# Input gains on the activations, query norms as four stacked products with transposes, a last item in halves, and a new written order, in a two-layer attention kernel

## The chip, the cores and the metric

The kernel runs on the 8 cores of one Trainium2 chip. Each core takes 4 of the 32 batch items and runs the whole program on them; the cores exchange nothing. The metric is the device time in microseconds (us) of the slowest core.

## What is computed

Two attention blocks follow each other, each added to x (32 items of 128 rows by 512 features). Cut to what matters:

```python
# block 0 (L0) and block 1 (L1), 16 heads of 64, one shared key and value head, plus one null key/value
xn = layernorm(x) * g_in                       # gain per feature
q  = xn @ Wq                                   # 512 -> 16 heads x 64
k, v = split(xn @ Wkv)                         # 512 -> 64 + 64
# block 1 only: q = q / |q| * q_scale;  k = k / |k| * k_scale, per head
sim  = q @ concat(null_k, k).T * scale + bias  # causal and key mask
out  = softmax(sim) @ concat(null_v, v)
x    = x + layernorm(out @ Wo) * g_out
# block 1's bias comes from a small network over relative positions (w0, w1, w2)
```

## The kernel before

A core has four items in each of two layers; the program counts them n = 0 to 7 (n = 4 to 7 is layer 1) and works on pairs s = 0 to 3 where a weight can serve two items. A pair's 256 rows are the moving side of the projections; the heads are taken in four groups g = 0 to 3 of four heads.

All products of rounded operands are made in three passes: each operand is split into a high part in the fast 32-bit format (fp32r) and a low part, and high x high, high x low and low x high are added up. ScalarE makes the high part, VectorE the low part. This holds for the weights (`weights`, tiles `wq_h`, `wq_l`), for the normalised x (`split_x`, tiles `xt_h`, `xt_l`) and for the attention output (`split_o`). The gain g_in is multiplied into the weights, by a per-partition scale.

TensorE's steps are `transpose_x(n)`, `project_queries(s, g, r)` (12 matmuls of 256 columns, r is a half of a group), `project_keys_values(s)`, `scores(n, g)`, `transpose_p(n, g)`, `attend(n, half)` (the attention product) and `output(n, c)` (3 matmuls of 512 columns for one of 8 chunks). `idle(k)` is k transposes of a constant, `net_positions` the first product of the bias network. `scores(n, g)` of layer 1 is followed on VectorE by `add(n, g)`, which multiplies by the query's inverse norm `q_rnorm`, adds the masked bias `bias_g` and takes the maximum; then ScalarE makes the exponentials (`exps`), VectorE the inverse of their sum (`sums`), GpSimd the product with it (`normalise`), and TensorE transposes the result. A score bank (`bank_s`) is shared by groups g and g + 2, so `scores(n, g)` waits until `add` of the group two before has read it.

The query norms of layer 1 take four steps for each group: ScalarE squares the projection (`copy_queries`, tile `q_squares`), TensorE sums over a head's 64 features (`query_norms(s, g)`, four products with two columns of ones, L1471), VectorE clamps from below (`clamp_query_norms`), and GpSimd raises to the power -1/2 (`query_norms` on GpSimd, L544, 8 elements in each of 128 partitions). GpSimd does the same for the two layer norms (`x_deviation`, `y_deviation`), after it has added epsilon.

Nothing is scheduled at run time. Each engine carries out its steps in the order in which the kernel writes them, one list for each engine at the end of its block, and waits at each step on counting semaphores:

```python
            project_queries(2, 3, 1)
            query_norms(2, 2)
            scores(4, 1)
            scores(4, 2)
            transpose_x(7)
```

A step that waits holds up all that stands behind it in its engine's list. Between the layers there is a dependence across all engines: `output(3, 7)` ends item 3 of layer 0, whose layer norm gives x of item 7 (`y_stats`, `y_center`, `y_finish`, `x_stats`, `x_normalise` on VectorE), and `transpose_x(7)` and `split_x(7)` must be over before pair 3's first projection.

## Time and profile before

| | |
|---|---|
| median of 3 runs | 188.44 us (188.05 to 188.63) |
| the profiled execution | 187.25 us, its slowest core's span 185.4 us |
| TensorE busy | 177.0 us, 95% of the span |
| VectorE, ScalarE, GpSimd busy | 131.1, 119.4 and 104.4 us |
| spans of the eight cores | 183.5 to 185.4 us |
| mean granted TensorE clock of the eight cores | 0.975 to 1.000 of full speed |

The span goes from the first to the last instruction of a core; 1.85 us of the profiled execution lie around it. "Busy" counts the time in which an engine's own instructions run. The chain of waits follows the work that ended last back from the end; where it names TensorE for long stretches, that engine went from one instruction to the next without waiting.

### The profile page before, as it was taken

The numbers are of one execution on the slowest core, as the hardware profiler recorded it, in microseconds if no ns is written. First come the engines' busy times: TensorE is split into PE (matmuls) and PEld (weight loads), VectorE is DVE, ScalarE is ACT, GpSimd is POOL, SyncE is SP. The second block draws the span as 40 slices with busy tenths as digits, with TensorE's granted clock in tenths as the row PEclk, the third lists the DMA queues.
The fourth block names the chain that finished last, engine by engine and source line by source line (L and its number), as shares of the span: only waits on it lengthen the run. The fifth ranks groups of instructions, "written<-read, shape, count | busy, mean of one in ns | idle before, by whom it ended". The sixth has DMA issues, their size and how long they took to land.

```text
span 185.4 us, 3831 instructions; the slowest of 8 cores (183.5 to 185.4 us)
## 1 busy us (share of the span) xinstructions
PE 177.0 (95%) x1108; PEld 157.2 (85%) x1108; DVE 131.1 (71%) x464; ACT 119.4 (64%) x414; POOL 104.4 (56%) x194
## 2 busy tenths in 40 slices
PE   6699999999999999999999999999999999999980
PEld 6569998699998888888998899999998888888860
DVE  4776758869428696699749598949697399475354
ACT  3471948687998568664984445796788566776200
POOL 1309077888166469723063379857897977564101
PEclk9958999999999999999999999999999999999997
DMA  4999999800004746860000000000000000100111
GB/s 136 249 308 349 321 328 343 284 15 0 0 4 53 94 75 133 214 244 0 0 5 0 0 2 4 0 2 4 0 2 4 2 0 0 41 16 4 57 57 57
DMA packets 7847, 15.77 MB, mean 85 GB/s; under 512 B 1938, under 2 KB 4370, under 8 KB 7188
## 3 DMA queue, kind: packets, MB, share of 16 engines
q1 hardware_dynamic: 7684, 15.28, 28.8%
q10 hardware_dynamic: 144, 0.26, 0.4%
q8 instruction: 9, 0.15, 0.3%
q14 instruction: 10, 0.08, 0.1%
HBM read 13.70 MB, written 1.84 MB: 84 GB/s over the span
## 4 chain that ended last, share of the span: by engine, by line
PE 93%; DMA 2%; DVE 2%; POOL 1%; POOLq 0%; issue 0%
PE bank_q L1392 25%; PE bank_y L1555 21%; PE bank_s L1512 12%; PE bank_o L1392 11%; PE bank_p L1521 6%; PE bank_t L1392 4%; PE bank_q L1471 3%; PE bank_q L1555 3%; PE bank_y L1392 2%; DMA x_all<-in_x 2%; PE bank_t L1438 2%; PE bank_o L1405 1%; PE bank_p L1400 1%; PE bank_y L1438 1%; PE bank_t L1490 0%; DVE x_all L1187 0%
## 5 line engine op out<-in xcount | busy, mean ns | idle before, releaser
L756 ACT ACTIVATE p_raw<-s_sb,neg_m 128x66 f32<-128x66 f32 (+1 forms) x128 | 46.4, 369 | 7.7 <-DVE neg_m L1149 4.2
L1392 PE MATMUL bank_q<-xt_h,wq_h 128*128 128x256 f32 x128 | 37.8, 295 | 0.0
L517 POOL TENSOR_TENSOR p_sb<-p_raw,rden 128x256 f32<-128x256 f32 x32 | 21.9, 684 | 27.2 <-DVE rden L1156 22.9
L1392 PE MATMUL bank_q<-xt_l,wq_h 128*128 128x256 f32 x128 | 36.2, 282 | 0.0
L1392 PE MATMUL bank_q<-xt_h,wq_l 128*128 128x256 f32 x128 | 36.1, 282 | 0.0
L508 POOL TENSOR_TENSOR bias_g<-bias,mask_row 128x260 f32<-128x260 f32 x32 | 22.5, 704 | 12.3 <-issue 5.4
L1512 PE MATMUL bank_s<-kt,qt 128*128 128x132 f32 (+1 forms) x128 | 26.6, 331 | 0.0
L1555 PE MATMUL bank_y<-wo_h,ot_h 128*128 128x512 f32 x56 | 25.3, 452 | 0.0
L1512 PEld LDWEIGHTS bank_s<-kt,qt 128*128 128x128 f32 x128 | 22.6, 189 | 3.2 <-issue 0.4
L764 ACT ACTIVATE pt<-bank_p 128x384 f32<-128x384 f32 x32 | 15.6, 486 | 15.0 <-PE bank_p L1521 14.9
L1392 PEld LDWEIGHTS bank_q<-xt_h,wq_h 128*128 128x128 f32 x128 | 24.5, 192 | 0.3 <-DVE xt_l L1068 0.2
L1392 PEld LDWEIGHTS bank_q<-xt_l,wq_h 128*128 128x128 f32 x128 | 24.6, 192 | 0.1
L756 ACT ACTIVATION_READ_ACCUMULATOR p_raw<-s_sb,neg_m 128x1 f32 x128 | 24.6, 192 | 0.0
L1392 PEld LDWEIGHTS bank_q<-xt_h,wq_l 128*128 128x128 f32 x128 | 24.4, 191 | 0.0
L1392 PE MATMUL bank_o<-pt,v 128*128 128x256 f32 x96 | 23.5, 381 | 0.0
L1555 PE MATMUL bank_y<-wo_h,ot_l 128*128 128x512 f32 x56 | 22.1, 395 | 0.0
L1555 PE MATMUL bank_y<-wo_l,ot_h 128*128 128x512 f32 x56 | 22.1, 395 | 0.0
L1392 PEld LDWEIGHTS bank_o<-pt,v 128*128 128x128 f32 x96 | 17.4, 190 | 2.1
L682 ACT ACTIVATE wq_h<-raw,cols_sb 128x256 fp32r<-128x256 f32 (+1 forms) x40 | 16.2, 482 | 4.6 <-DMA raw<-in_wkv 4.3
L980 DVE SCALAR_TENSOR_TENSOR wq_l<-raw,cols_sb,wq_h 128x256 fp32r<-128x256 f32 (+1 forms) x40 | 15.9, 462 | 2.6 <-ACT wq_h L682 2.5
L1143 DVE SCALAR_TENSOR_TENSOR s_sb<-bank_s,q_rnorm,bias_g 128x130 f32<-128x130 f32 (+1 forms) x64 | 15.9, 311 | 2.3 <-POOL bias_g L509 1.5
L1140 DVE CUSTOM_DVE_ANT_0 s_sb<-bank_s,bias_g 128x130 f32<-128x130 f32 (+1 forms) x64 | 12.7, 253 | 5.7 <-POOL bias_g L509 2.7
(125 smaller groups left out, 367.9 us busy)
## 6 DMA issues: line engine op xcount, KB each, us to landing
raw<-in_wq SPq DMA_DIRECT2D x8, 512.0 KB, 10.6
wo_raw<-in_wo SPq DMA_DIRECT2D x4, 1024.0 KB, 12.9
w_sb<-in_w SPq DMA_DIRECT2D x1, 1024.0 KB, 13.4
out_x<-x_all SPq DMA_DIRECT2D x4, 256.0 KB, 2.0
bias<-in_bias SPq DMA_DIRECT2D x1, 784.0 KB, 10.4
x_all<-in_x SPq DMA_DIRECT2D x3, 256.0 KB, 13.4
bias_table<-net SPq DMA_DIRECT2D x1, 768.0 KB, 10.3
raw<-in_wkv SPq DMA_DIRECT2D x2, 256.0 KB, 6.5
```

Of the source, the lines that this page charges most:

```text
L508: pool.tensor_tensor(low_blocks(to), low_blocks(of), row.unsqueeze(1).broadcast_to([P, 2, LOW]), ALU.add)
L517: pool.tensor_tensor(to[:, 0:2 * P].rearrange("p (e j) -> p e j", e=2), low_blocks(of)[:, :, 2:LOW], r[:, 0:2, :].broadcast_to([P, 2, P]), ...
L682: act.activation(wq_h[:, c, cols], raw_group(g)[:, c, :], ACT.Copy, scale=g_in_sb[:, layer, c:c + 1])\
L756: last = act.activation(p_raw[:, g % 2, lo:hi], s_sb[:, g % 2, lo:hi], ACT.Exp, bias=neg_m[:, h:h + 1], scale=-1.0 if layer_of(n) == 0 els ...
L764: act.activation(pt[:, g, :], bank_p[:, 0:PW], ACT.Copy).then_inc(pt_ready[g], 1)
L980: dve.scalar_tensor_tensor(out=wq_l[:, c, cols], in0=raw_group(g)[:, c, :], scalar=g_in_sb[:, layer, c:c + 1], in1=wq_h[:, c, cols].bitcas ...
L1140: last = dve.tensor_tensor_reduce(out=to, in0=of, in1=b, scale=-1.0, scalar=MOST, op0=ALU.add, op1=ALU.min, accum_out=neg_m[:, h:h + 1])
L1143: last = dve.scalar_tensor_tensor(out=to, in0=of, scalar=q_rnorm[:, slot_of(n), h:h + 1], in1=b, op0=ALU.mult, op1=ALU.add)
L1392: last = pe.matmul(to, a, b, start=(k == 0), stop=(k == len(passes) - 1))
L1512: last = pe.matmul(to, qt[:, k, g, u, :], kt[:, k, :, 0:seen], start=True, stop=True)
L1521: last = pe.transpose(bank_p[:, cols], p_sb[:, g % 2, cols], ident[:, :])
L1555: last = pe.matmul(bank_of_y(n)[:, :], a[:, c, :], b, start=(c == 0 and k == 0), stop=(c == OC - 1 and k == 2))
```

## The change

It has five parts. (1) The gain g_in is multiplied into x when it is copied from PSUM: `split_x` is four instructions of 128 columns on ScalarE and four on VectorE in place of one of 512 each, and `weights` is one instruction for a group (the first group of layer 0 in two halves) in place of four. The low part of layer 0's key and value weights moves to GpSimd (`first_key_weights`). (2) The query norms of a pair are taken for all four groups at once: four products that have the ones as 32 weights columns and the 512 squares as moving columns, each written to its own 32 partitions of a bank; then a copy to SBUF, four transposes, one clamp step in two halves, and GpSimd's power for one item at a time, 16 elements in a partition. (3) The output of the last item is made in two feature halves in banks of their own, with halves of its layer norm and of its store. (4) Epsilon is added on VectorE instead of GpSimd, x of item 1 is loaded from SyncE's queue instead of ScalarE's, and `idle` has 24, 4 and 10 transposes instead of 20, 4 and 6. (5) The lists of all four compute engines are written in another order. The attention product stays as it is.

```diff
             def query_norms(s, a):
+                pool.wait_ge(q_clamp, 2 * (s - 2) + a + 1)
+                pool.wait_ge(s_ready[3], 2 * s)
+                pool.tensor_tensor(q_rnorm[:, a, :], q_clamped[:, a, :], minus_half[:, :], ALU.pow).then_inc(q_rnorm_ready, 1)
...
             def weights(layer, g):
-                for c in range(KC):
-                    act.activation(wq_h[:, c, cols], raw_group(g)[:, c, :], ACT.Copy, scale=g_in_sb[:, layer, c:c + 1])\
-                        .then_inc(w_h_ready, 1)
+                for cols, raw_cols in parts_of(layer, g):
+                    act.activation(wq_h[:, :, cols], raw_group(g)[:, :, raw_cols], ACT.Copy).then_inc(w_h_ready, 1)
...
             def split_x(n):
-                act.activation(xt_h[:, :, cols], bank_of_x(n)[:, :].rearrange("p (c t) -> p c t", c=KC), ACT.Copy)\
-                    .then_inc(xt_h_ready, 1)
+                act.wait_ge(columns_loaded, 16)
+                for c in range(KC):
+                    act.activation(xt_h[:, c, cols], bank_of_x(n)[:, c * P:(c + 1) * P], ACT.Copy,
+                                   scale=g_in_sb[:, layer_of(n), c:c + 1]).then_inc(xt_h_ready, 1)
...
+            def copy_query_norms(s):
+                act.wait_ge(q_norm_psum, s - 1)
+                act.activation(q_sums, bank_q[0][:, :].rearrange("p (a u t) -> p a u t", a=2, u=2), ACT.Copy)\
+                    .then_inc(q_sums_copied, 1)
...
-                dve.tensor_tensor(xt_l[:, :, cols], bank_of_x(n)[:, :].rearrange("p (c t) -> p c t", c=KC),
-                                  xt_h[:, :, cols].bitcast(F32), ALU.subtract).then_inc(xt_ready, 1)
+                for c in range(KC):
+                    dve.wait_ge(xt_h_ready, KC * n + KC)
+                    last = dve.scalar_tensor_tensor(out=xt_l[:, c, cols], in0=bank_of_x(n)[:, c * P:(c + 1) * P],
+                                                    scalar=g_in_sb[:, layer_of(n), c:c + 1],
+                                                    in1=xt_h[:, c, cols].bitcast(F32), op0=ALU.mult, op1=ALU.subtract)
+                last.then_inc(xt_ready, 1)
...
+            def clamp_query_norms(s):
+                dve.wait_ge(q_norm_transposed, s - 1)
+                wait(dve, q_rnorm_ready, 2 * (s - 2))
+                sums = bank_q[0][:, :].rearrange("p (a u g j) -> p a u g j", a=2, u=2, g=G)
+                for a in range(2):
+                    heads = q_clamped[:, a, :].rearrange("p (g u e) -> p g u e", g=G, u=2)
+                    for u in range(2):
+                        last = dve.tensor_scalar(heads[:, :, 1 - u, :], sums[:, a, u, :, 0:2], TINY, None, ALU.max)
+                    last.then_inc(q_clamp, 1)
...
             def add(n, g):
-                    dve.wait_ge(q_rnorm_ready, group_index(pair_of(n), g) + 1)
+                    dve.wait_ge(q_rnorm_ready, n - B + 1)
...
-            def query_norms(s, g):
-                for a in range(2):
-                    for u in range(2):
-                        at = HG * a + 2 * (1 - u)
-                        last = pe.matmul(bank_q[g % 2][:, at:at + 2], q_squares[:, a, u, :], head_ones[:, :], start=True, stop=True)
+            def query_norms(s):
+                pe.wait_ge(q_squared, G * (s - 1))
+                for g in range(G):
+                    last = pe.matmul(bank_q[0][g * QUADRANT:(g + 1) * QUADRANT, :], head_ones[:, :],
+                                     q_squares[:, g, :, :, :].rearrange("p a u t -> p (a u t)"), start=True, stop=True)
+                last.then_inc(q_norm_psum, 1)
+            def transpose_query_norms(s):
+                pe.wait_ge(q_sums_copied, s - 1)
+                for k in range(4):
+                    last = pe.transpose(bank_q[0][:, k * P:(k + 1) * P], q_sums[:, k // 2, k % 2, :], ident[:, :])
+                last.then_inc(q_norm_transposed, 1)
...
+            def output_last(c, h):
+                pe.wait_ge(ot_ready[2 * c // OC], N)
+                hi, lo = wo_chunk(LAYERS - 1, c)
+                for k, (a, b) in enumerate(((ot_h, hi), (ot_h, lo), (ot_l, hi))):
+                    last = pe.matmul(last_y(h), a[:, c, :], b[:, feature_half(h)], start=(c == 0 and k == 0),
+                                     stop=(c == OC - 1 and k == 2))
```

The written order is shown at two places, both where the program passes from layer 0 to layer 1.

TensorE before, from the end of `project_queries(2, 3, 1)` (L1392): L1471 is `query_norms`, L1512 `scores` (bank_s0 for groups 0 and 2, bank_s1 for 1 and 3), L1438 `transpose_x(7)`, L1521 `transpose_p(4, 0)`, and the L1392 row with bank_t is pair 3's key and value projection.

```order
L1392 MATMUL bank_q1<-xt_h,wq_l 128x4x64
L1471 MATMUL bank_q0<-head_ones,q_squares 128x2 [waits g_ready2,q_squared,head_ones_ready]
...
L1512 MATMUL bank_s1<-kt,qt 128x260 [waits null_col,s_ready3,kt_ready,g_ready1]
...
L1512 MATMUL bank_s0<-kt,qt 128x260 [waits null_col,s_ready0,kt_ready,g_ready2]
...
L1438 MATMUL bank_t<-ident,xn 128x128 [waits kt_ready,xt_ready,v_ready_of_pair,xn_ready]
...
L1471 MATMUL bank_q1<-head_ones,q_squares 128x2 [waits g_ready3,q_squared,head_ones_ready]
...
L1521 MATMUL bank_p<-ident,p_sb 128x128 [waits pt_ready3,p_ready0]
...
L1512 MATMUL bank_s1<-kt,qt 128x260 [waits null_col,s_ready1,kt_ready,g_ready3]
...
L1392 MATMUL bank_t<-xt_h,wq_h 128x256 [waits w_ready,xt_ready]
```

TensorE of the changed kernel at the same place, from the end of `project_queries(2, 3, 1)` (L1470): the two L1516 steps are `transpose_x(6)` and `transpose_x(7)`, L1549 is `query_norms(2)`, L1557 `transpose_query_norms(2)`, L1598 `scores` of groups 0, 1 and 2 of item 4, and the L1470 row with its waits is `project_queries(3, 0, 0)`.

```order
L1470 MATMUL bank_q1<-xt_h,wq_l 128x4x64
L1516 MATMUL bank_t<-ident,xn 128x128 [waits kt_ready,v_ready_of_pair,xn_ready]
...
L1549 MATMUL bank_q0<-raw,head_ones 32x512 [waits g_ready2,q_squared,head_ones_ready]
...
L1516 MATMUL bank_t<-ident,xn 128x128 [waits kt_ready,xt_ready,v_ready_of_pair,xn_ready]
...
L1557 MATMUL bank_q0<-ident,raw 128x128 [waits q_sums_copied]
...
L1598 MATMUL bank_s0<-kt,qt 128x260 [waits null_col,s_ready2,kt_ready,g_ready0]
...
L1598 MATMUL bank_s1<-kt,qt 128x260 [waits null_col,s_ready3,kt_ready,g_ready1]
...
L1470 MATMUL bank_q0<-xt_h,wq_h 128x4x64 [waits g_ready2,q_clamp,xt_ready,w_ready]
...
L1598 MATMUL bank_s0<-kt,qt 128x260 [waits null_col,s_ready0,kt_ready,g_ready2]
```

Before, all four scores of item 4 could follow their own group's norm, and the last norm product came after three of them. Now one step sums the squares of all four groups, `transpose_x(7)` stands between it and its transposes, and every score of item 4 comes after them.

GpSimd of the changed kernel at the same place: L557 is `x_deviation(7)`, L570 the query norms' power, L537 and L538 `masked_bias`, L546 and L548 `normalise`.

```order
L557 TENSOR_TENSOR x_rstd<-x_var_eps,minus_half 128x1 [waits x_var_done,consts_ready,xn_ready]
L570 TENSOR_TENSOR q_rnorm<-q_clamped,minus_half 128x16 [waits s_ready3,q_clamp]
L537 TENSOR_TENSOR bias_g<-bias,mask_row 128x260 [waits mask_ready,s_ready0,nulls_placed,bias1_loaded]
L538 TENSOR_TENSOR bias_g<-bias,mask_row 128x132
L546 TENSOR_TENSOR p_sb<-p_raw,rden 128x256 [waits pt_psum2,rden_ready0]
L548 TENSOR_TENSOR p_sb<-p_raw,rden 128x128
L537 TENSOR_TENSOR bias_g<-bias,mask_row 128x260 [waits mask_ready,s_ready1,nulls_placed,bias1_loaded]
...
L570 TENSOR_TENSOR q_rnorm<-q_clamped,minus_half 128x16 [waits s_ready3,q_clamp]
L546 TENSOR_TENSOR p_sb<-p_raw,rden 128x256 [waits pt_psum3,rden_ready1]
...
L537 TENSOR_TENSOR bias_g<-bias,mask_row 128x260 [waits mask_ready,s_ready2,nulls_placed,bias1_loaded]
```

Before, four powers of 8 elements (L544) stood spread over this stretch, one for each group of both items; now there are two of 16 elements, the first for item 4 ahead of its masked biases, the second for item 5 ahead of `normalise(4, 1)` and `masked_bias(5, 0)`.

## Rows read from the trace of the kernel before

**Rows 1.** The page: span, busy time of the engines, shares of the chain.

```profile
span 185.4 us, 3831 instructions; the slowest of 8 cores (183.5 to 185.4 us)
PE 177.0 (95%) x1108; PEld 157.2 (85%) x1108; DVE 131.1 (71%) x464; ACT 119.4 (64%) x414; POOL 104.4 (56%) x194
PE 93%; DMA 2%; DVE 2%; POOL 1%; POOLq 0%; issue 0%
```

**Rows 2.** Chain that ended last, in order of time (start us, us, what): two early pieces.

```profile
13.08 2.56 PE bank_t L1392 x12
...
31.74 3.43 PE bank_y L1392 x8
```

**Rows 3.** The same chain between the layers.

```profile
104.51 1.50 PE bank_y L1555 x6
...
107.66 0.66 PE bank_s L1512 x4
108.32 2.88 PE bank_q L1392 x24
111.19 0.44 PE bank_t L1438 x4
...
113.06 0.79 PE bank_q L1471 x8
```

**Rows 4.** The same chain, a probability transpose and an attention product.

```profile
157.68 0.33 PE bank_p L1521 x3
158.00 1.30 PE bank_o L1392 x6
```

**Rows 5.** ScalarE in order of time (start us, us, what).

```profile
25.68 1.14 ACT L778 ACTIVATE q_squares<-bank_o,cols_sb 128x128 f32<-128x128 f32 x4 [2.52 <-PE bank_o L1412]
...
110.76 0.40 ACT L756 ACTIVATE p_raw<-s_sb,neg_m 128x130 f32<-128x130 f32 x1
...
112.11 0.19 ACT L756 ACTIVATION_READ_ACCUMULATOR p_raw<-s_sb,neg_m 128x1 f32 x1
...
113.65 0.59 ACT L709 ACTIVATE qt<-bank_q 128x512 f32<-128x512 f32 x1
114.13 0.60 ACT L713 ACTIVATE q_squares<-bank_q 128x512 f32<-128x512 f32 x1
```

**Rows 6.** VectorE in order of time.

```profile
8.50 1.14 DVE L980 SCALAR_TENSOR_TENSOR wq_l<-raw,cols_sb,wq_h 128x128 fp32r<-128x128 f32 x4
...
11.35 0.69 DVE L1068 TENSOR_TENSOR xt_l<-bank_y,xt_h 128x512 fp32r<-128x512 f32 x1 [1.11 <-ACT xt_h L701]
...
108.36 1.00 DVE L1143 SCALAR_TENSOR_TENSOR s_sb<-bank_s,q_rnorm,bias_g 128x130 f32<-128x130 f32 x4
...
109.93 0.54 DVE L1061 TENSOR_SCALAR xn<-x_all,x_mean_var,x_rstd 128x512 f32<-128x512 f32 x1
```

**Rows 7.** GpSimd in order of time, layer 1.

```profile
102.15 0.70 POOL L550 TENSOR_TENSOR k_rnorm<-k_clamped,minus_half 128x2 f32<-128x2 f32 x1 [1.67 <-DVE k_clamped L1084]
...
108.75 0.58 POOL L528 TENSOR_TENSOR x_rstd<-x_var_eps,minus_half 128x1 f32<-128x1 f32 x1
109.30 1.65 POOL L544 TENSOR_TENSOR q_rnorm<-q_clamped,minus_half 128x8 f32<-128x8 f32 x1
...
115.83 0.69 POOL L508 TENSOR_TENSOR bias_g<-bias,mask_row 128x260 f32<-128x260 f32 x1
116.48 0.45 POOL L509 TENSOR_TENSOR bias_g<-bias,mask_row 128x132 f32<-128x132 f32 x1
...
119.47 0.61 POOL L517 TENSOR_TENSOR p_sb<-p_raw,rden 128x256 f32<-128x256 f32 x1 [0.22 <-DVE rden L1156]
120.05 0.40 POOL L519 TENSOR_TENSOR p_sb<-p_raw,rden 128x128 f32<-128x128 f32 x1
```

**Rows 8.** The chain's end.

```profile
180.25 0.71 DVE y_moments_sb L1169
...
182.16 0.75 DVE x_all L1187
```

More of the change, by code:

```diff
@@ L232, in raw_group, with parts_of @@
             return part.rearrange("p (c n) -> p c n", c=KC)
+        def parts_of(layer, g):
+            cols = group_columns(g)
+            step = (cols.stop - cols.start) // halves_of(layer, g)
+            return [(slice(at, at + step), slice(at - cols.start, at - cols.start + step))
+                    for at in range(cols.start, cols.stop, step)]
         def wo_chunk(layer, c):
@@ L1260, in _ @@
+            split_o(0, 1)
+            sums(2, 0)
+            weights(1, 0)
+            sums(2, 1)
             output_lows(0, 7)
+            add(2, 2)
+            split_o(1, 0)
             values_out(1)
-            split_o(1, 0)
+            y_stats(0)
+            y_center(0)
+            add(2, 3)
+            sums(2, 2)
+            split_o(1, 1)
             add(3, 0)
-            sums(2, 2)
-            y_stats(0)
+            y_finish(0)
             sums(2, 3)
-            y_center(0)
+            x_stats(4)
@@ L1698, in _ @@
-            scores(5, 1)
-            project_queries(3, 2, 0)
-            scores(5, 2)
-            transpose_p(4, 2)
-            query_norms(3, 1)
-            project_queries(3, 2, 1)
-            attend(4, 0)
-            scores(5, 3)
+            project_queries(3, 1, 1)
+            scores(5, 1)
+            scores(5, 2)
+            project_queries(3, 2, 0)
+            transpose_p(4, 1)
+            scores(5, 3)
+            project_queries(3, 2, 1)
+            transpose_p(4, 2)
+            attend(4, 0)
@@ L1706, in _ @@
+            transpose_keys_values(3)
+            transpose_p(4, 3)
+            project_queries(3, 3, 0)
+            attend(4, 1)
+            transpose_p(5, 0)
+            project_queries(3, 3, 1)
+            output(4, 0)
+            transpose_p(5, 1)
+            output(4, 1)
+            query_norms(3)
+            output(4, 2)
+            output(4, 3)
             transpose_keys(3)
-            transpose_p(4, 3)
-            query_norms(3, 2)
-            project_queries(3, 3, 0)
+            output(4, 4)
```

743 lines of the change are left out of this document (382 added, 361 removed).

## Prediction

> **What bounds the kernel now.** I read the page first: TensorE is busy for 177.0 of 185.4 us, no other engine over 71%, and 93% of the chain of work that ended last is TensorE [rows 1]. Then the chain in order of time: from the first product at 13.08 to the statistics at 180.25 it is TensorE alone, one piece ending where the next begins [rows 2, 8]. So 167 us are a sum of TensorE's pieces with no wait in it, and two things can move the end: TensorE work added or removed, and waits that the new order opens. What is saved on ScalarE, VectorE or GpSimd counts only where it shortens a wait.
>
> **TensorE work.** The old norms are eight pieces like the one of 0.79 us: 6.3 us [rows 3]. The new ones are, for each of two pairs, four products with 512 moving columns and four transposes (0.44, as `transpose_x` in rows 3). No row shows a product on a quarter of the array's columns. Four 32-bit products with 512 moving columns on the full array took 3.43 us as eight passes of 0.43 [rows 2]. If the quarters do not overlap, the norms' products cost 3.43; if all four run side by side, they cost one product's two passes, 0.86. I take 2.15: the two passes of a product use one quarter and follow each other, while the next product's first pass can run beside the last one's second, so that four products take five passes of 0.43. The ends go into the range. The norms are then 2 x (2.15 + 0.44) = 5.2: -1.1 us. The last item in halves is 48 matmuls of 256 columns (0.12 each, by 2.88 for 24) for 24 of 512 (0.25 and a little less, by 1.50 for 6) [rows 3]: +0.1 at most.
>
> The page TensorE: Matmul & The Clock Gate of the Trainium skill, section Part 3: Packing small matmuls, has matmuls in different column groups of the array run at the same time, a few nanoseconds apart. By it the four products would cost about 0.9; no run here shows it yet, and it is a rival below.
>
> **The start.** The first product begins at 13.08 [rows 2], though item 1's low part was over at 12.04 [rows 6]; TensorE was still at `net_positions` and `idle`. In the new order `net_positions` comes behind the first projection. The key weights' low part leaves VectorE (1.14 us [rows 6]), while four pieces of `split_x` cost about 1.14 in place of 0.69, twice, so x is again ready near 12.0. TensorE begins about 1.0 sooner and gives back 0.86 for `net_positions` (two passes at 0.43). I take -0.2, between -0.5 and +0.5. Through layer 0 I followed both orders up to the layer's end with the trace's durations and found nothing that TensorE waits for: the copies and splits are one to three steps ahead.
>
> **Between the layers: new waits.** Put t = 0 at the end of `output(3, 7)`. TensorE then has `transpose_keys` (0.2, half of `transpose_x`) and three halves of projections (1.43 each, 2.88 for 24 matmuls [rows 3]): it ends `project_queries(2, 3, 1)` at 4.5 and `transpose_x(6)` at 4.95. The step behind it, `query_norms(2)`, needs the squares of group 3: ScalarE's copy and square take 1.08 (113.65 to 114.73 [rows 5]) and end at 5.6. **Wait 0.7.** The products end at 7.8. `transpose_x(7)` needs `split_x(6)` to have left the shared bank: ScalarE's four pieces 5.6 to 6.7 (1.14 for four pieces of 128 with a scale [rows 5]), VectorE's four 6.7 to 7.85 (1.14 [rows 6]); it ends at 8.3. ScalarE copies the sums 7.85 to 8.4, and the transposes run to 8.9. **Wait 0.15.** Two scores (0.66 each [rows 3]) end at 10.2. `project_queries(3, 0, 0)` needs `split_x(7)`: ScalarE 8.4 to 9.5, VectorE to 10.7. **Wait 0.5**; it ends at 12.1. Behind it stands `scores(4, 2)`, whose bank comes free when `add(4, 0)` has read it, and that needs GpSimd's power.
>
> The power's cost rests on three rows: 1, 2 and 8 elements in a partition take 0.58, 0.70 and 1.65 us [rows 7], so 0.12 to 0.16 for each further element. No row has 16; at the last slope (0.95 for 6 more) it is 1.65 + 8 x 0.158 = 2.9. If it did not grow past 8 elements it would be 1.65, and those are my bounds. Clamps to about 9.2, power to 12.15, `add(4, 0)` (1.00 [rows 6]) to 13.2: **wait 1.05**.
>
> Before, a power of 8 elements for one group was enough for the first score, three more followed behind other work, and TensorE had `project_queries(2, 2, 0)` and the norm products to do at this place. So this stretch gains 0.7 + 0.15 + 0.5 + 1.05 = 2.4 us of waits.
>
> Three more places hang on GpSimd. `scores(5, 2)` waits for `add(5, 0)`. From the end of `add(4, 0)` the chain is: maxima 0.57 (108.36 to 109.93, less 1.00 [rows 6]), exponentials 1.55 (110.76 to 112.30 [rows 5]), inverse and handovers 0.2 (my estimate, as the clamp's 0.25 below), `normalise` 1.0, `masked_bias` 1.1, power 2.9, `normalise` 1.0, `masked_bias` 1.1 [rows 7], add 1.0: 10.4. TensorE has from `scores(4, 2)` four scores (2.6), four projection pieces (5.7) and a transpose (0.33 [rows 4]), 8.7. **Wait 1.6**, by which `project_queries(3, 2, 0)` and all behind it are late. For pair 3, from the transposed sums: clamp 0.25, power 2.9, add 1.0, handovers 0.1, 4.25, against two scores, an attention product of 1.30 and a transpose [rows 4], 2.95: **wait 1.3** at `scores(6, 2)`. Item 7's power (2.9) then stands ahead of `normalise(6, 1)`: from `add(6, 0)`'s end, waiting for `exps(6, 0)`, about 8.3 us against 7.7 of TensorE's: **wait 0.6** at `transpose_p(6, 1)`. In all 2.4 + 1.6 + 1.3 + 0.6 = 5.9 us.
>
> **The tail.** Behind the last product stand statistics (0.71) and, after the power, the last multiply (0.75) [rows 8]. In halves the statistics shrink by some 0.3, but the second half's centring and multiply both follow the first's, which gives about that back; the stored half is shorter. I take 0, within 0.4. The weights in one instruction for four, and epsilon on VectorE, are hidden behind TensorE's work; they would cost at most their own saving if that cover were gone.
>
> **Sum.** -1.1 + 0.1 - 0.2 + 5.9 + 0 = +4.7 us on the profiled execution's 187.25: 191.9. The median of the runs shown, 188.44, lies 1.2 above that execution, so I forecast 193.1.
>
> **Rivals.**
> - *The power does not grow with the elements* (16 cost 1.65). For it: the written order would then fit, as each of the three scores would be ready within 0.1 of TensorE's arrival. Against: the three rows grow steadily. Then the waits are 0.7 + 0.15 + 0.5 and hardly more, 1.5: +0.3, 188.7.
> - *The quarters overlap fully* (0.86), which is what the Trainium skill's rule above would give. TensorE saves another 2 x 1.29 = 2.6; at pair 2 `transpose_x(7)` waits for `split_x(6)` anyway, and the waits there grow by 1.0: +3.1, 191.5.
> - *They do not overlap at all* (3.43): +2.6 of work and +0.5 of waits: +7.8, 196.2. Against it only that the passes are on different columns.
> - *Faster: the cover holds.* The mechanism is a cheap chain from the clamps to the adds: power 1.65 and products 0.86 together. TensorE saves 3.7 in the norms and waits 2.7 (0.7, 1.3 and 0.7 at pair 2): 187.3. With the quarters side by side, the power would have to cost under about 2.2 us for this side; at 2.9 it is slower whatever the quarters do.
>
> **How the numbers follow.** Forecast case 0.45, its own range 191.5 to 194.5 (each wait is good to some tenths); full overlap 0.20; no overlap 0.10; power of 1.65 0.17; faster 0.08. The range 188.5 to 195.5 leaves out the faster rival and most of the no-overlap one. About 0.3% is what a measurement of this kernel can tell from no change. Slower by more: 0.45 + 0.20 + 0.10 and a little of the fourth case, 0.78; within it 0.09, faster 0.13 (the last rival and the fourth case where the quarters overlap as well).
>
> **What the profile after would show.** Right: norm products (L1549) 2.15 us a pair; power (L570) 2.9; in the chain, pieces of VectorE and GpSimd after `project_queries(2, 3, 1)`, and TensorE idle before `scores(4, 2)`, `scores(5, 2)` and `scores(6, 2)`, 5 to 6 us in all; a first product near 12.1. Wrong: a power near 1.7, a chain that stays TensorE throughout, or waits in layer 0 where I found none.

## The result and the profile after

The changed kernel takes 196.40 us (median of three; 196.08 to 196.78) beside 188.28 us of the kernel before (four runs): a ratio of 1.043, 95% interval 1.040 to 1.046, or +8.1 us. In some executions the cores of one die or of both get a lower clock from end to end and the time is some per cent longer; these (here one of 209.98 us) are left out of every time and ratio of this document. Predicted were 193.1 us and a range that ended at 195.5. The direction was right and the size too small.

The profiled execution took 196.4 us. The page of its slowest core, as rows 1 was for before:

```profile
span 194.6 us, 3825 instructions; the slowest of 8 cores (190.1 to 194.6 us)
PE 177.7 (91%) x1100; PEld 156.5 (80%) x1100; DVE 132.8 (68%) x476; ACT 118.5 (61%) x411; POOL 105.7 (54%) x175
PEclk9979999999999999999999978996999969999998
PE 69%; issue 10%; POOL 9%; DVE 6%; DMA 3%; SPq 1%; ACT 1%; POOLq 1%; DVEq 0%; ACTq 0%
```

Two things stand out beside [rows 1]. TensorE's share of the chain of waits fell from 93% to 69%; GpSimd and VectorE are now in it, and 10% "issue", time in which an engine on the chain waited for nothing that the profile shows. And TensorE is busy 177.7 us, 0.7 more than before, although it was given less work. The PEclk row, the clock granted to TensorE in tenths of full speed, says why: four slices in the span's second half stand at 6 to 8 tenths, where before all but the last are at 9.

TensorE in order of time between the layers and in layer 1: every row with idle time ahead of it (start us, us, what, [idle before <- what ended it]).

```profile
111.78 1.06 PE L1549 MATMUL bank_q<-raw,head_ones 128*32 128x512 f32 x8 [0.79 <-issue]
114.02 0.68 PE L1516 MATMUL bank_t<-ident,xn 128*128 128x128 f32 x4 [1.17 <-DVE xt_l L1112]
120.10 0.90 PE L1598 MATMUL bank_s<-kt,qt 128*128 128x260 f32 x4 [0.59 <-DVE s_sb L1191]
131.40 1.54 PE L1598 MATMUL bank_s<-kt,qt 128*128 128x260 f32 x4 [2.14 <-DVE s_sb L1191]
155.09 1.33 PE L1598 MATMUL bank_s<-kt,qt 128*128 128x260 f32 x4 [2.10 <-DVE s_sb L1191]
```

These are `query_norms(2)`, `transpose_x(7)` and the scores (4,2), (5,2) and (6,2), that is group 2 of items 4, 5 and 6: 6.8 us of waits, at places that the prediction had named. A scores step took 0.66 in the chain of before [rows 3]; in the chain of after the two behind the long waits take 1.54 and 1.33, and two in a row show the same in one trace, first behind the waits of 0.79 and 1.17, then at full clock:

```profile
115.34 2.74 PE L1598 MATMUL bank_s<-kt,qt 128*128 128x260 f32 x8
...
124.26 1.49 PE L1598 MATMUL bank_s<-kt,qt 128*128 128x260 f32 x8
```

GpSimd holds the powers that the scores wait for:

```profile
115.91 2.92 POOL L570 TENSOR_TENSOR q_rnorm<-q_clamped,minus_half 128x16 f32<-128x16 f32 x1 [4.87 <-DVE q_clamped L1125]
...
124.82 3.36 POOL L570 TENSOR_TENSOR q_rnorm<-q_clamped,minus_half 128x16 f32<-128x16 f32 x1
128.16 0.61 POOL L546 TENSOR_TENSOR p_sb<-p_raw,rden 128x256 f32<-128x256 f32 x1
...
150.38 3.43 POOL L570 TENSOR_TENSOR q_rnorm<-q_clamped,minus_half 128x16 f32<-128x16 f32 x1 [1.28 <-DVE q_clamped L1125]
```

The first one began after GpSimd had been idle for 4.87 us; it could not start sooner, since its clamps come only when all four groups are projected, squared, summed and transposed. The granted clock in three stretches of TensorE behind waits, and in the last one (window, its length, busy us of each engine, PEclk):

```profile
core 5: us, PE busy (x) PEld busy (x) DVE busy (x) ACT busy (x) POOL busy (x), PEclk, DMA share, GB/s
113.00:118.00 5.00, 3.98 (x17) 3.63 (x18) 2.32 (x12) 1.64 (x5) 2.09 (x1) 0.66 0.02 5
131.40:136.30 4.90, 4.90 (x25) 4.65 (x26) 3.95 (x17) 2.37 (x10) 2.31 (x5) 0.65 0.02 3
155.10:160.00 4.90, 4.90 (x18) 4.14 (x19) 4.27 (x16) 3.17 (x16) 4.20 (x7) 0.65 0.02 5
165.00:189.00 24.00, 24.00 (x142) 21.10 (x141) 15.11 (x44) 12.90 (x51) 10.55 (x20) 1.00 0.08 30
```

0.65 is a mean over time at the 1.2 GHz level and time at the 2.4 GHz level. Ahead of each fall TensorE had stood idle: 0.79 and 1.17 us, then 2.14, then 2.10. The kernel before worked from 100 to 165 us without a gap, at 1.00:

```profile
core 1: us, PE busy (x) PEld busy (x) DVE busy (x) ACT busy (x) POOL busy (x), PEclk, DMA share, GB/s
100.00:165.00 65.00, 65.00 (x440) 59.63 (x439) 50.34 (x163) 43.97 (x166) 47.60 (x76) 1.00 0.02 5
```

A wait does not always bring the fall. All eight cores of this execution have nearly the same waits (the other seven also one of 0.68 us ahead of `project_queries(3, 0, 0)`, which core 5's slower work fills), but only core 5, the slowest, shows a lower clock behind the waits of 0.79 and 1.17; behind the wait at scores(5,2) four cores show it (0, 2, 5 and 6), and behind the one at scores(6,2) seven, all but core 0. Core 7 kept its clock at scores(5,2), core 0 at scores(6,2) (each core's twelve microseconds from the wait's start, and its next rows with idle time):

```profile
core 7: us, PE busy (x), PEclk, DMA share, GB/s
128.49:140.49 12.00, 9.87 (x72) 1.00 0.01 2
130.69 0.90 PE L1598 MATMUL bank_s<-kt,qt 128*128 128x260 f32 x4 [2.13 <-DVE s_sb L1191]
152.82 1.16 PE L1598 MATMUL bank_s<-kt,qt 128*128 128x260 f32 x4 [2.11 <-DVE s_sb L1191]
...
core 0: us, PE busy (x), PEclk, DMA share, GB/s
151.91:163.91 12.00, 9.51 (x49) 1.00 0.01 2
162.36 0.55 PE L1607 MATMUL bank_p<-ident,p_sb 128*128 128x128 f32 x3 [0.40 <-POOL p_sb L548]
170.67 1.53 PE L1470 MATMUL bank_o<-pt,v 128*128 128x256 f32 x6 [0.31 <-DVE ot_l L1210]
173.95 0.47 PE L1641 MATMUL bank_y<-wo_h,ot_h 128*128 128x512 f32 x1 [0.75 <-DVE y_t L1259]
```

From scores(5,2) to scores(6,2) core 7 takes 22.13 us and core 5, with the fall, 23.69. Core 0 without the fall at scores(6,2) gains nothing: it meets three new waits, 1.5 us in all.

The Trainium skill, TensorE: Matmul & The Clock Gate, section "Part 1: The HAM clock gate (the "warmup" mystery)", has the array's clock halved while TensorE is too little busy. By that rule a wait can cost more than its length, and the slowest core's trace agrees: clock 0.65 for about 4.9 us after a wait of 2.1.

The end of the chain, which answers to [rows 8]:

```profile
188.98 0.02 issue
189.01 0.79 DVE y_moments_sb L1231 x2
...
191.93 0.48 DVE x_all L1251
```

The chain leaves TensorE at 188.98, 8.75 us later than before (180.23). That is the end of the last output's first half; TensorE's last matmul, for the second half, ends at 189.3, and from there it is 5.3 us to the end of the span in place of 5.2:

```profile
189.04 0.27 PE L1654 MATMUL bank_q<-wo_h,ot_l 128*128 128x256 f32 x1
```

### The profile page after: what moved, and what is told of

Same layout as the page of the kernel before. It is cut to its first block, busy times and chain, and to the rows that moved or that the text cites. A ratio compares the mean times of both kernels' runs of the same rounds, so it can differ in the third digit from the quotient of the medians.

```text
span 194.6 us, 3825 instructions; the slowest of 8 cores (190.1 to 194.6 us)
## 1 busy us (share of the span) xinstructions
PE 177.7 (91%) x1100; PEld 156.5 (80%) x1100; DVE 132.8 (68%) x476; ACT 118.5 (61%) x411; POOL 105.7 (54%) x175
## 4 chain that ended last, share of the span: by engine, by line
PE 69%; issue 10%; POOL 9%; DVE 6%; DMA 3%; SPq 1%; ACT 1%; POOLq 1%; DVEq 0%; ACTq 0%
PE bank_y L1641 19%; PE bank_q L1470 18%; PE bank_s L1598 9%; PE bank_o L1470 9%; PE bank_p L1607 5%; POOL q_rnorm L570 3%; PE bank_t L1470 3%; DMA raw<-in_wkv 3%; PE bank_q L1654 3%; PE bank_y L1470 2%; DVE s_sb L1191 2%; POOL bias_g L537 2%; POOL bias_g L538 1%; POOL p_sb L548 1%; DVE xt_l L1112 1%
## 5 line engine op out<-in xcount | busy, mean ns | idle before, releaser
L795 ACT ACTIVATE p_raw<-s_sb,neg_m 128x66 f32<-128x66 f32 (+1 forms) x128 | 46.5, 373 | 11.9 <-DVE neg_m L1197 7.3
L1470 PE MATMUL bank_q<-xt_h,wq_h 128*128 128x256 f32 x128 | 38.4, 300 | 0.0
L546 POOL TENSOR_TENSOR p_sb<-p_raw,rden 128x256 f32<-128x256 f32 x32 | 22.5, 703 | 27.3 <-DVE rden L1204 14.3
L1470 PE MATMUL bank_q<-xt_l,wq_h 128*128 128x256 f32 x128 | 36.6, 286 | 0.0
L1470 PE MATMUL bank_q<-xt_h,wq_l 128*128 128x256 f32 x128 | 36.5, 285 | 0.0
L1598 PE MATMUL bank_s<-kt,qt 128*128 128x132 f32 (+1 forms) x128 | 28.4, 353 | 4.8 <-DVE s_sb L1191 4.8
L1598 PEld LDWEIGHTS bank_s<-kt,qt 128*128 128x128 f32 x128 | 23.8, 203 | 8.4 <-issue 5.4
L537 POOL TENSOR_TENSOR bias_g<-bias,mask_row 128x260 f32<-128x260 f32 x32 | 25.5, 798 | 8.1 <-DVE neg_m L1188 4.8
L1470 PEld LDWEIGHTS bank_q<-xt_h,wq_h 128*128 128x128 f32 x128 | 24.9, 195 | 1.1 <-issue 0.9
L1470 PEld LDWEIGHTS bank_q<-xt_l,wq_h 128*128 128x128 f32 x128 | 24.8, 194 | 0.0
L1470 PEld LDWEIGHTS bank_q<-xt_h,wq_l 128*128 128x128 f32 x128 | 24.7, 193 | 0.0
L1470 PE MATMUL bank_o<-pt,v 128*128 128x256 f32 x96 | 23.3, 379 | 0.0
L809 ACT ACTIVATE ot_h<-bank_o,cols_sb 128x512 fp32r<-128x512 f32 x16 | 11.0, 686 | 13.6 <-PE bank_o L1470 13.6
L1470 PEld LDWEIGHTS bank_o<-pt,v 128*128 128x128 f32 x96 | 17.3, 189 | 2.1
L1210 DVE SCALAR_TENSOR_TENSOR ot_l<-bank_o,cols_sb,ot_h 128x512 fp32r<-128x512 f32 x16 | 11.9, 744 | 9.7 <-ACT ot_h L809 9.6
L1607 PE MATMUL bank_p<-ident,p_sb 128*128 128x128 f32 x96 | 16.2, 278 | 0.0
```

The costliest lines, as they stand in the source:

```text
L537: pool.tensor_tensor(low_blocks(to), low_blocks(of), row.unsqueeze(1).broadcast_to([P, 2, LOW]), ALU.add)
L546: pool.tensor_tensor(to[:, 0:2 * P].rearrange("p (e j) -> p e j", e=2), low_blocks(of)[:, :, 2:LOW], r[:, 0:2, :].broadcast_to([P, 2, P]), ...
L795: last = act.activation(p_raw[:, g % 2, lo:hi], s_sb[:, g % 2, lo:hi], ACT.Exp, bias=neg_m[:, h:h + 1], scale=-1.0 if layer_of(n) == 0 els ...
L809: act.activation(ot_h[:, 4 * half:4 * half + 4, :], bank_o[:, :].rearrange("p (c t) -> p c t", c=4), ACT.Identity, bias=null_v_col).then_i ...
L1210: dve.scalar_tensor_tensor(out=ot_l[:, cs, :], in0=bank_o[:, :].rearrange("p (c t) -> p c t", c=4), scalar=null_v_col, in1=ot_h[:, cs, :]. ...
L1470: last = pe.matmul(to, a, b, start=(k == 0), stop=(k == len(passes) - 1))
```

## The experiments

My theory: the loss is the late chain from the clamps over GpSimd's power to the first sums, and the clock that falls behind the waits it makes. Rivals: the order in which TensorE's scores are written, GpSimd's whole load, and the other parts of the change. Each kernel below was timed beside the kernel before on the same chip; its ratio to before is given. Not all ran on the same chip, so they are compared by these ratios, and 1% is 1.9 us. Unless an edit says otherwise it is made on the changed kernel.

**TensorE's order (e1_order).**

```diff
-            scores(4, 2)
             project_queries(3, 0, 1)
+            scores(4, 2)
...
-            scores(5, 2)
             project_queries(3, 2, 0)
             transpose_p(4, 1)
+            scores(5, 2)
...
-            scores(6, 2)
             output(4, 5)
             transpose_p(5, 3)
             output(4, 6)
+            scores(6, 2)
```

> Theory (waits for the late norm chain, set by the place of three scores in TensorE's order, plus the clock that falls behind them): the three scores find their banks free or nearly so, the 4.8 us of waits in front of them shrink to under 1 us, the granted clock stays near 1.00 in 131 to 160, and the time is 188.5 us (187.5 to 190). Rival (ScalarE, VectorE and GpSimd have too much to do between the layers, whatever TensorE's order): the waits come back a few pieces later, and the time stays above 193 us.

Measured: 194.94 us, ratio 1.034 (1.030 to 1.038): 1.7 us less than the changed kernel, where I expected 8. The waits moved, as the rival said (waits of TensorE from 100 to 165 us: who for whom, us in total, times, longest):

```profile
PE bank_s L1598 <- DVE s_sb L1191: 2.3, 4, 1.1
PE bank_p L1607 <- POOL p_sb L548: 2.3, 3, 1.1
```

The probability transposes now wait 2.3 us for GpSimd's normalised rows and the scores still wait 2.3. TensorE was busy 57.8 of the 65 us from 100 to 165, at a clock of 1.00. Its waits there are 7.2 us, no less than the changed kernel's 6.8, so the gain of 1.7 is not from shorter waits; it is close to what keeping the clock is worth in e2 below. So the place of the three scores is not the cause: the chain behind the clamps sets the pace of this stretch, and TensorE has slack in it.

**The waits filled (e2_fill).**

```diff
+            fill(6, bank_p, pt_ready[3], 4)
             query_norms(2)
+            fill(8, bank_p, pt_ready[3], 4)
             transpose_x(7)
...
+            fill(4, bank_p, pt_ready[3], 4)
             scores(4, 2)
...
+            fill(16, bank_p, pt_ready[0], 5)
             scores(5, 2)
...
+            fill(16, bank_q[0], q_clamp, 4)
             scores(6, 2)
```

(`fill(n, ...)` is n transposes of the identity.)

> Fills the waits with transposes of the identity into banks that are free at that time; nothing waits less. Theory (the clock falls because TensorE stood idle): the granted clock stays at 1.00 from 111 to 160, the pieces behind the waits take their usual time, and the kernel gains what the slow clock cost, some 3.5 us: 193 us (192 to 194.5). Rival (the clock falls for another reason, or its price is hidden in the next wait): 196.5 to 197.5 us.

Measured: 194.72 us, ratio 1.034 (1.031 to 1.037): 1.8 us less than the changed kernel. The clock:

```profile
core 7: us, PE busy (x) PEld busy (x) DVE busy (x) ACT busy (x) POOL busy (x), PEclk, DMA share, GB/s
112.00:117.00 5.00, 4.18 (x32) 3.44 (x29) 2.63 (x12) 1.93 (x6) 2.09 (x1) 1.00 0.02 5
130.00:135.00 5.00, 4.59 (x37) 4.50 (x37) 4.32 (x19) 3.50 (x15) 3.18 (x7) 1.00 0.00 0
150.00:155.00 5.00, 4.64 (x34) 4.06 (x33) 3.54 (x13) 2.58 (x12) 3.22 (x5) 1.00 0.00 0
```

More work on TensorE made the kernel faster, and the clock is 1.00 in all three places (on the other seven cores too, from 100 us on), so the fall did come from standing idle. Its price is half of what I expected, and the time 0.2 above my range, because a faster TensorE runs into the same late chain: `y_t` (0.8), `p_sb` (0.4) and others are newly waited for.

**The power left out (e3_mult), and the same in the kernel before (e6_before_mult).**

```diff
-                pool.tensor_tensor(q_rnorm[:, a, :], q_clamped[:, a, :], minus_half[:, :], ALU.pow)
+                pool.tensor_tensor(q_rnorm[:, a, :], q_clamped[:, a, :], minus_half[:, :], ALU.mult)
```

> The power of the 16 query norms is left out: a multiplication of the same 16 elements stands in its place (so the scores are scaled wrongly, the work around is the same). Theory: a multiplication takes under 0.8 us in place of 3.1, the waits before scores(4,2), (5,2) and (6,2) fall from 4.8 us to under 0.5, the waits of 0.8 and 1.2 ahead of them stay, and the time is 189 us (188 to 190.5). Rival (the waits come from the load on VectorE and ScalarE, the power is only what ends last by chance): over 193 us.

> The kernel before, its query norms' power left out (a multiplication of the same 8 elements instead, so the scores are scaled wrongly). Theory: there the power lies beside TensorE's own work and nothing waits for it, so the time stays within 0.5 us of the kernel before's. If the same change as in e3_mult gained several us here too, the power would be a cost of both kernels and not of the new norms' place in the order.

Measured: 186.23 us, ratio 0.989 (0.986 to 0.992), for the changed kernel, 2.8 us less than I expected; 188.35 us, ratio 1.000 (0.998 to 1.002), for the kernel before, as expected. All of TensorE's waits from 100 to 165 us in e3_mult:

```profile
111.45 1.07 PE L1549 MATMUL bank_q<-raw,head_ones 128*32 128x512 f32 x8 [0.79 <-issue]
113.69 0.63 PE L1516 MATMUL bank_t<-ident,xn 128*128 128x128 f32 x4 [1.17 <-DVE xt_l L1112]
116.75 0.36 PE L1470 MATMUL bank_q<-xt_h,wq_h 128*128 128x256 f32 x1 [0.67 <-issue]
```

This is the decisive pair. The power costs the changed kernel 10.2 us (1.043 less 0.989) and the kernel before nothing, though it spends more time in it there: eight powers of 1.64 to 2.03 us (14.3) beside four of 2.9 to 3.4 (12.6). In the kernel before each group has its own norm, so the first power runs long ahead, the second at 109.30 [rows 7]:

```profile
98.83 1.66 POOL L544 TENSOR_TENSOR q_rnorm<-q_clamped,minus_half 128x8 f32<-128x8 f32 x1 [2.57 <-DVE q_clamped L1078]
```

Its result is ready at 100.5 and waits for 8 us: the first sum starts at 108.36 [rows 6]. After the change it starts at 118.96. And without the power the rest of the change is 2.1 us faster than before.

**The power in smaller pieces (e4_halfpow, e5_groups).** e4: two instructions of 8 elements an item. e5: the kernel before's four of 8 elements a pair, for both items at once.

```diff
-            query_norms(2, 0)
+            query_norms(2, 0, 0)
             masked_bias(4, 2)
+            query_norms(2, 0, 1)
             normalise(4, 0)
...
```

> The same power in two instructions of 8 elements, the second behind the next piece of work of GpSimd. Theory: 1.65 us each, so the first group of each item is ready some 1.3 us earlier, the waits at the three scores fall by 1.3 each, less what the second half delays: 192.5 us (191 to 194). Rival (GpSimd's whole load is the bound, not the power's place): the two halves cost a little more than the one and the time is 196 to 197 us.

> The power cut and placed as in the kernel before: per pair four instructions of 8 elements, one per group of heads, both items at once, between GpSimd's other steps; all else as in the changed kernel. Theory (what costs is the 3 us that the first sum of each item waits for): the first group's power takes 1.65 in place of 3.1 us, no power is left in front of item 5's and item 7's first sums, the waits at the three scores fall under 2 us in all, and the time is 192.5 us (191 to 194). If the quarter-array norms themselves, their copy and their transposes were the loss, it would stay above 195.

Measured: e4 193.18 us, ratio 1.026 (1.022 to 1.030), as expected; e5 194.58 us, ratio 1.033 (1.030 to 1.036), 0.6 above my range. Both gain, but 3.2 and 2.0 us of 10.2. Shortening the first piece only hands part of the delay on. In e5 the waits at scores are 1.61 and 0.20 in item 4's and 5's stretch and 0.84 in pair 3's, and the longest one is now at a probability transpose, which waits for GpSimd's normalised rows:

```profile
155.87 0.55 PE L1613 MATMUL bank_p<-ident,p_sb 128*128 128x128 f32 x3 [2.66 <-POOL p_sb L548]
```

**Two scores moved ahead between the layers (e7_bound_groups on e5, e8_bound_half on e4).**

```diff
             transpose_x(6)
+            scores(4, 0)
             query_norms(2)
+            scores(4, 1)
             transpose_x(7)
             transpose_query_norms(2)
-            scores(4, 0)
-            scores(4, 1)
```

> e5_groups and in TensorE's order scores(4,0) and scores(4,1) moved ahead of query_norms(2) and transpose_x(7), to fill the waits of 0.8 and 1.2 us there. Theory: TensorE works 1.3 us in them, the norms come that much later in the worst case 0.7 us, and the waits of the first sum take part of it back: 1 us less than e5_groups (0 to 2 less). Rival (the chain from the clamps over GpSimd to the first sum is the bound of the stretch): no less than e5_groups, as every step on that chain is as late or later.

> e4_halfpow with the same two scores moved. Theory: 192.2 us (191 to 193.2), 1 us less than e4_halfpow. Rival (GpSimd's chain is the bound there): as e4_halfpow or up to 0.5 us more, the waits only turn up later, before scores(5,2) or the probability transposes.

Measured: 193.95 us, 1.032 (1.027 to 1.036), and 193.46 us, 1.025 (1.022 to 1.029): no difference from e5 and e4. TensorE in e8, between the layers:

```profile
113.33 0.63 PE L1522 MATMUL bank_t<-ident,xn 128*128 128x128 f32 x4 [0.31 <-DVE xt_l L1118]
116.40 0.36 PE L1476 MATMUL bank_q<-xt_h,wq_h 128*128 128x256 f32 x1 [2.00 <-DVE xt_l L1118]
```

The wait ahead of `transpose_x(7)` shrank, and `project_queries(3, 0, 0)` waits 2.00 for the same `split_x(7)`. The rival was right.

**The power on ScalarE (e10_lnexp), and three kernels upon it.**

```diff
...
+                act.activation(q_log[:, :, :], q_clamped[:, :, :], ACT.Ln).then_inc(q_logged, 1)
+                act.wait_ge(q_logged, s - 1)
+                act.activation(q_rnorm[:, :, :], q_log[:, :, :], ACT.Exp, scale=-0.5).then_inc(q_rnorm_ready, 2)
```

> The power is taken off GpSimd: ScalarE computes the same value as exp(-0.5 ln x), two instructions of 32 elements for a pair, between split_x(7) and exps(4,0), and at the same place for pair 3; all else as in the changed kernel. Theory (the only large loss is the power on GpSimd's chain): as in e3_mult, 186.5 us (185.5 to 188), now with the right result; a reload of ScalarE's table for the other function could add a microsecond or two a pair in front of exps(4,0) and exps(6,0), where the upper end comes from. Rival: if ScalarE's queue becomes the bound, over 190.

> e10_lnexp with scores(4,0) and scores(4,1) moved ahead of query_norms(2) and transpose_x(7), which gained nothing while GpSimd's power set the pace. Theory: with the power off the chain TensorE is the bound again, and the 0.8 and 1.2 us in front of the two steps are filled: 1.2 us less than e10_lnexp (0.5 to 2). Rival: the waits there only move behind the scores: no difference.

> e10_lnexp with the last item's output product in one bank and whole instructions, as before, in place of the two halves (both halves are still stored apart). Prediction's term: halves cost +0.1 on TensorE and 0 within 0.4 in the tail; so this is 0.1 us less than e10_lnexp, within 0.5 either way.

> e10_lnexp with the gain left out of x (the two steps of the split are then one instruction of 512 columns instead of four of 128 on ScalarE and on VectorE; the projections are computed without the gain). Theory: each split is over 0.5 us sooner on ScalarE and 0.4 on VectorE, so the waits of 0.8 + 1.2 + 0.7 us between the layers shrink by some 1.3 in all and the first product comes up to 1 us sooner: 1.5 us less than e10_lnexp (0.5 to 2.5). If scaling x costs nothing, no difference.

Measured: e10 197.2 us, ratio 1.046 (1.040 to 1.052), 10.7 above what I expected and over the rival's 190. e12 (196.5) and e13 (193.8) rest on a single run each and e11 on none, so their questions stay open here. ScalarE in e10, pair 3, on core 3:

```profile
147.48 1.28 ACT L756 ACT_TABLE_LOAD   x1
148.78 0.23 ACT L756 ACTIVATE q_log<-q_clamped 128x32 f32<-128x32 f32 x1
149.08 1.28 ACT L758 ACT_TABLE_LOAD   x1
150.38 0.23 ACT L758 ACTIVATE q_rnorm<-q_log 128x32 f32<-128x32 f32 x1
```

The clamps were done at 144.4. The step waited there behind a copy ahead of it in ScalarE's list, my placing, and then took 3.1 us with its two table loads: the norms were ready at 150.6, and TensorE waited 4.95 us at scores(6,2). GpSimd was relieved of all its powers and the kernel was no faster, so GpSimd's load alone is not the cause; the time from clamp to sum, here over 6 us, is what the runs have in common. (e13 is 3.4 us below e10; e16 below asks the same question again.)

**The power by VectorE (e14_newton; e15 with three moves of TensorE's order).** A first value from the number's bits and two steps of Newton, seven short instructions for a pair:

```diff
+                dve.tensor_scalar(q_rnorm[:, :, :].bitcast(I32), q_clamped[:, :, :].bitcast(I32), -0.5, 1597463007.0,
+                                  ALU.mult, ALU.add).then_inc(q_step, 1)
+                for k in range(2):
+                    dve.wait_ge(q_step, steps + 3 * k + 1)
+                    dve.scalar_tensor_tensor(out=q_part[:, :, :], in0=q_clamped[:, :, :], scalar=-0.5, in1=q_rnorm[:, :, :],
+                                             op0=ALU.mult, op1=ALU.mult).then_inc(q_step, 1)
...
```

> The power leaves GpSimd and no engine raises to a power: VectorE computes the inverse square root in seven short instructions of 32 elements for a pair (a first value from the bits of the number, two steps of Newton), behind split_x(7) and behind clamp_query_norms(3). Theory (the loss is the time between the clamps and the first sum, whoever fills it, and the power standing in front of item 5's and 7's steps): seven instructions at about 0.17 us are 1.2 us once a pair in place of 3.1 twice, so nearly the time of e3_mult, 187 us (186 to 188.5), and faster than the kernel before. Rival (VectorE's own queue becomes the bound): over 190.

> e14_newton with three changes of TensorE's order: scores(4,0) and scores(4,1) ahead of query_norms(2) and transpose_x(7), project_queries(3,0,1) ahead of scores(4,2). Theory: with the chain short the waits of 0.8 and 1.2 us and that of the first sum are filled by ready work: 1.5 us less than e14_newton (0.5 to 2.5). Rival: the chain still sets the pace: no difference, as in e7 and e8.

Measured: e14 190.05 us, ratio 1.009 (1.006 to 1.013); e15 189.75 us, 1.007 (1.004 to 1.010), so the three moves gained nothing clear, as their rival said. The chain of seven, in VectorE's order of time:

```profile
116.48 0.17 DVE L1123 TENSOR_SCALAR q_rnorm<-q_clamped 128x32 int32<-128x32 int32 x1
...
117.81 0.19 DVE L1132 SCALAR_TENSOR_TENSOR q_rnorm<-q_part,q_rnorm 128x32 f32<-128x32 f32 x1
118.04 1.00 DVE L1196 SCALAR_TENSOR_TENSOR s_sb<-bank_s,q_rnorm,bias_g 128x130 f32<-128x130 f32 x4
```

1.5 us from clamp to sum gives 1.009, some 3 us (GpSimd) give 1.043, and under a microsecond (e3) 0.989: the chain's length orders the three. I had expected e14 within a microsecond of e3, and faster than the kernel before; by the ratios it is 3.9 us above e3. Waits that e3 does not have are 2.5 of them: 0.86 and 0.82 at scores and 0.8 at an output product, for VectorE's `y_t`. The rest is not assigned. It still gives back 6.4 of the 8.1 us with the right result.

**The other two parts, with the power out of the way (e16_mult_nogain, e17_mult_whole).** On e3: the gain left out of x (below for ScalarE, and the same on VectorE), and the last item in one piece.

```diff
-                for c in range(KC):
-                    act.activation(xt_h[:, c, cols], bank_of_x(n)[:, c * P:(c + 1) * P], ACT.Copy,
-                                   scale=g_in_sb[:, layer_of(n), c:c + 1]).then_inc(xt_h_ready, 1)
+                act.activation(xt_h[:, :, cols], bank_of_x(n)[:, :].rearrange("p (c t) -> p c t", c=KC), ACT.Copy)
```

> e3_mult with the gain left out of x, so that each split is one instruction of 512 columns on ScalarE and one on VectorE in place of four of 128. Tells what scaling x costs when GpSimd's power is out of the way: the waits of 0.8 + 1.2 + 0.7 us between the layers become shorter by 1.3 and the first product comes up to 1 us sooner, 1.5 us less than e3_mult (0.5 to 2.5); if the split is hidden, no difference.

> e3_mult with the last item's output product whole, in one bank. Prediction's term was +0.1 on TensorE and 0 in the tail for the halves: 0.1 us less than e3_mult, within 0.5 either way; the tail of the trace behind the last product, 5.6 us with halves, becomes about 5.2.

Measured: e16 183.7 us (two runs), ratio 0.974 (0.970 to 0.978); e17 187.34 us, ratio 0.995 (0.992 to 0.998). By the ratios scaling x costs 2.8 us, about twice what I expected; e3 ran on another chip, which makes this good to about 1 us (see e17). TensorE in e16:

```profile
110.35 1.07 PE L1545 MATMUL bank_q<-raw,head_ones 128*32 128x512 f32 x8 [0.79 <-issue]
111.61 0.63 PE L1512 MATMUL bank_t<-ident,xn 128*128 128x128 f32 x4 [0.20 <-DVE xt_l L1110]
```

The waits between the layers are 1.0 us in place of 2.6, and the first product starts at 9.7 to 11.3 us on the eight cores in place of 10.4 to 11.9: 1.6 and 0.6 to 1 us, together 2.2 to 2.6 of the 2.8. For the last item in one piece the ratio says 1.1 us slower, the trace 0.4 faster: the tail behind the last product is 5.1 us in place of 5.6, and from the first product to the last TensorE takes 167.0 us in e17 and 167.1 in e3. The two ran on different chips, and the first product varies over the cores by more than a microsecond. What the halves are worth, within about 1 us, stays open.

**All together, with the gain back in the weights (e18_newton_wgain, e19_newton_wgain_order).**

> e14_newton with the gain of x put back into the weights, as in the kernel before (four instructions a weight group with a scale on ScalarE and on VectorE, the key weights' low part on VectorE again; each split of x one instruction). Theory: it keeps most of the 2.8 us that e16 showed for the undone scaling of x between the layers and loses some of what the start gained: 188 us (186.5 to 189.5), 2 us less than e14_newton and near or under the kernel before. Rival: the four times more weight instructions open waits in layer 0, whose orders were made without them: as e14_newton or slower.

> e18 with the three changes of TensorE's order of e15. Theory: as little as there, 0.3 us less than e18 (1 less to 0.3 more).

Measured: e18 188.66 us, ratio 1.002 (1.000 to 1.005); e19 188.97 us, 1.004 (1.002 to 1.006), the moves again without a gain. By the ratios 1.3 of the 2.8 us comes back in a kernel that computes the reference. It ties with the kernel before; none of the versions with the right result beat it.

## Why the prediction was wrong

**Right:** what bounds the kernel, the direction, and most of the places of the waits. The waits one by one, predicted, measured on the slowest core (5) and, in brackets, on a core whose clock did not fall there: `query_norms(2)` 0.7 and 0.79; `transpose_x(7)` 0.15 and 1.17; `project_queries(3, 0, 0)` 0.5 and 0 (0.68); scores(4,2) 1.05 and 0.59 (0.88); scores(5,2) 1.6 and 2.14; scores(6,2) 1.3 and 2.10; `transpose_p(6, 1)` 0.6 and 0. In sum 5.9 and 6.8 (7.8).

**Wrong, the step that failed: the new waits were priced as idle time only.** No term stood for the granted clock. TensorE's work and waits on the slowest cores of the two profiled executions, against the forecast (us):

| term | forecast | measured |
|---|---|---|
| query norms on TensorE | -1.1 | -3.3 |
| last item in halves, on TensorE | +0.1 | +0.1 |
| start | -0.2 | +0.2 |
| waits | +5.9 | +6.8 |
| TensorE's work at a lower clock | none | +5.2 |
| tail | 0 | +0.1 |
| sum | +4.7 | +9.15 (196.4 less 187.25) |

The 5.2 are what the other rows leave over, and the clock rows bear them out: the three stretches lack 0.34 of 5.0 us and twice 0.35 of 4.9, 5.1 us of full speed. Two scores took 2.74 us there and 1.49 at full clock, a half of a projection (x12) 2.37 behind the wait of 2.14 and 1.43 before.

The 5.2 are not the price of the clock in the kernel's time, since slower work fills waits that come otherwise. Experiment e2 puts the price at 1.8 us. Within one execution the cores say the same: the first fall makes the way from `query_norms(2)` to scores(5,2) 0.5 longer (19.62 us on core 5, 19.16 on core 0), the second costs 1.6, the third nothing. With the clock kept (e2) the time is 194.7, inside the forecast's range, but still 1.6 above 193.1.

**Also wrong: the waits were too short and the norm products too dear, and the two errors partly cancel.** That part of the nearness is luck.
- The power was forecast from three smaller sizes as 2.9. The first took 2.92; those ahead of scores(5,2) and scores(6,2) took 3.36 and 3.43, which is most of what these two waits are longer by (0.5 and 0.8).
- I took 2.15 us for four products on quarters of the array, between no overlap and full overlap. They took 1.06 in each pair, near the bound of 0.86: this term was 2.2 us too dear. The Trainium skill's rule on packing (TensorE: Matmul & The Clock Gate, section "Part 3: Packing small matmuls — row/col tiling"), which I had as a rival at 0.20, was right: eight passes that take 3.43 on the full array [rows 2] are 3.2 times as fast side by side. My reason against it was that only the next product's first pass can run beside the last one's second; 1.06 leaves no room for five passes one after another. As the rival said, part of the gain became waiting: `transpose_x(7)` then waits 1.17 for the split rather than 0.15. The rival's 191.5 us missed as well, for want of the clock and with the same waits too short.

**Small terms.** The start: in TensorE's rows the first product came 0.4 sooner (12.31 for 12.73; 13.08 in [rows 2] is where the chain's piece begins), behind a wait of 3.12 us where `net_positions` (2.07) stood before. The end of `output(3, 7)` came at 106.08 for 106.01; by then the new order had done one half of a projection more (1.43) and two norm steps fewer (1.58). So the start is +0.2 in place of -0.2, and the cores' first products lie 1.4 us apart in one execution. Scaling x was costed through its waits between the layers, 1.35 together; with the power gone it is worth 2.8 (e16), of which the start is a part that I had set at nothing.

**The rivals.** "The power does not grow" was wrong: 16 elements took 2.9 to 3.4 us, not 1.65. "Faster: the cover holds" needed a power under about 2.2 us. With hardly any power at all (e3) the kernel is at 186.2, near its 187.3, and its three waits between the layers are 2.6 us in all where the rival had 2.7, so its mechanism was sound and the condition not met.

## What to carry to other kernels

An operation that merges several independent small results into one cheaper step also makes the first of them wait for the last. Ask when the first consumer could start before and after, and count everything from there, also work on engines that look half idle: here the power was free while it ran in early gaps and cost 10 us once it stood between the last input and the first consumer. Where TensorE has worked without a gap before, allow for a lower clock behind each new wait, and fill the waits with idle work once to see what the clock is worth. Test a suspected long step by putting a short one of the same shape in its place before rearranging the lists around it.

## What the runs showed of the hardware

- GpSimd's power on 128 partitions: 0.55 to 0.73, 0.70, 1.64 to 2.03 and 2.90 to 3.43 us for 1, 2, 8 and 16 elements in a partition; a multiplication of 16 elements in its place 0.22 to 0.74 us.
- Four 32-bit products on a quarter of the array's columns each, 512 moving columns, ran in 1.06 us together (eight passes of 0.59 that overlap):

```profile
L1549 PE MATMUL bank_q<-raw,head_ones x16: 590/592/617, 111.8 to 146.5; 128*32 128x512 f32 x16
```

- Waits of 2.1 us were followed by a granted clock of 0.65 over some 4.9 us on the slowest core; of the eight cores with the same waits four showed a fall behind the first of them and seven behind the second. Transposes of the identity in the same waits kept all eight at 1.00.
- TensorE's slower work cost less than it took longer: 5.2 us of it, 1.8 us of the kernel's time.
- One step on 512 columns of ScalarE took 0.60 us, four of 128 columns with a scale 1.14; a table load of ScalarE 1.28 us.
